# Two partition groups for the heads of a round, and tile-by-tile stacking of rounds 0 and 1

## The diff under test

Heads of tiles 2 and 3 are rotated by 64 partitions: the columns of the query and key weights and the biases are loaded in that order, so that round r takes group r of tiles 0 and 1 and group r+4 of tiles 2 and 3. Rounds 0 and 1 are sent tile by tile, all on SyncE's queue (round 1 went by ScalarE's queue), and rounds 2 to 7 in halves of two tiles, eight DMAs to a round in place of four. The projections of tile 3 are moved behind the first maxima, and each value projection is given as two half-products in steps 2 to 9.

```diff
-EARLY_TILES = (slice(0, 2), slice(2, 4))
-VALUE_STEPS = (1, 3, 4, 6)
+GROUP_SHIFT = (0, 0, 4, 4)
+HALF_TILES = (slice(0, 2), slice(2, 4))
+VALUE_STEP = 2
+VALUE_BANKS = (6, 7, 6, 4)
+EARLY_QK = 6
...
-        q_hi = at("q_hi", ra, [P, NJ, T], F32R)
-        q_lo = at("q_lo", ra + 8192, [P, NJ, T], F32R)
+        q_parts = at("q_parts", ra, [P, 2, NJ, T], F32R)
...
+        def group(j, r):
+
+            return (r + GROUP_SHIFT[j]) % HT
+
+        def shifted(j):
+
+            n = KD * GROUP_SHIFT[j]
+            return [(dst, src) for dst, src in ((slice(n, P), slice(0, P - n)), (slice(0, n), slice(P - n, P))) if dst.stop > dst.start]
...
+                if name in ("mbq", "mbk"):
+                    for j in range(NJ):
+                        for d, f in shifted(j):
+                            eng.dma_start(vec_rows[COL[name] + j:COL[name] + j + 1, d], src[j:j + 1, f]).then_inc(done, 16)
...
             def stack_rounds(b, after):
-                for tiles, done in zip(EARLY_TILES, stacked_early):
-                    sp.wait_ge(qk_lo.sem, qk_lo.at(b, 2 * tiles.stop))
-                    sp.wait_ge(qk_hi.sem, qk_hi.at(b, 2 * tiles.stop))
-                    stack_round(sp, 0, tiles, done)
-                for r in range(2, RING):
-                    stack_round(sp, r, slice(0, NJ), stacked[r])
-                for r in range(RING, HT):
-
-                    sp.wait_ge(scored.sem, scored.at(b, 2 * PER_ROUND * (r + 1 - RING)))
-                    stack_round(sp, r, slice(0, NJ), stacked[r % RING])
+                def stack_tiles(r, tiles):
+
+                    g = KD * group(tiles.start, r)
+                    n = (KD, 2, (tiles.stop - tiles.start) * T)
+                    k = k_parts[g:g + KD, :, tiles, :].rearrange("p a j t -> p a (j t)")
+                    for block in range(2):
+                        q = q_parts[g:g + KD, block, tiles, :].rearrange("p (a j) t -> p a (j t)", a=1).broadcast_to(n)
+                        for dst, src in ((QS, q), (KS, k)):
+                            at0 = ROW_PARTS + 2 * KD * block
+                            dst = dst[r % RING][at0:at0 + 2 * KD, tiles, :].rearrange("p j t -> p (j t)")
+                            sp.dma_start(dst.bitcast(F32), src.bitcast(F32)).then_inc(stacked[r % RING][tiles.stop - 1].sem, 16)
+
+                for j in range(NJ):
+                    sp.wait_ge(qk_lo.sem, qk_lo.at(b, 2 * j + 2))
+                    sp.wait_ge(qk_hi.sem, qk_hi.at(b, 2 * j + 2))
+                    stack_tiles(0, slice(j, j + 1))
+                    if j > 0:
+                        stack_tiles(1, slice(j - 1, j))
+                stack_tiles(1, slice(NJ - 1, NJ))
+                for r in range(2, HT):
+                    if r >= RING:
+
+                        sp.wait_ge(scored.sem, scored.at(b, 2 * PER_ROUND * (r + 1 - RING)))
+                    for tiles in HALF_TILES:
+                        stack_tiles(r, tiles)
...
-                act.wait_ge(qk_hi.sem, qk_hi.at(b, 2 * NJ))
-                act.wait_ge(qk_lo.sem, qk_lo.at(b, 2 * NJ))
-                stack_round(act, 1, slice(0, NJ), stacked[1])
-                for t in range(NT):
+                for t in range(2):
                     copy_values(t)
...
+                copy_values(2)
                 stack_max(0)
+                copy_values(3)
...
-                for n in range(2 * NJ):
+                for n in range(EARLY_QK):
                     low_part(n)
...
+                    if 0 < m <= 2 * NJ - EARLY_QK:
+                        low_part(EARLY_QK + m - 1)
...
-                for n in range(2 * NJ):
+                for n in range(EARLY_QK):
                     if n == NJ and before is not None:
                         pe.wait_ge(eo_added.sem, eo_added.at(before, 2 * TOP))
                     project_qk(n)
...
+                    if m < STEPS and i % (2 if g < 2 else 4) == 0:
+                        j = i // 2 if g < 2 else i // 2 + 1
+                        pe.wait_ge(stacked[g % RING][j].sem, stacked[g % RING][j].at(b, 4 * 16 * len([r for r in range(g % RING, g + 1, RING) if r < 2 or j % 2])))
...
-                    if m in VALUE_STEPS:
-                        values(VALUE_STEPS.index(m))
+                    if 0 <= m < 2 * NJ - EARLY_QK:
+                        project_qk(EARLY_QK + m)
+                    if VALUE_STEP <= m < VALUE_STEP + ND * NT:
+                        values((m - VALUE_STEP) // ND, (m - VALUE_STEP) % ND)
```

More of the change, by code:

```diff
@@ L187, in build @@
         y_den = at("y_den", ra + 28672, [P, ND, T])
-        q_hi = at("q_hi", ra, [P, NJ, T], F32R)
-        q_lo = at("q_lo", ra + 8192, [P, NJ, T], F32R)
+        q_parts = at("q_parts", ra, [P, 2, NJ, T], F32R)
         k_parts = at("k_parts", ra + 16384, [P, 2, NJ, T], F32R)
-        k_hi, k_lo = k_parts[:, 0, :, :], k_parts[:, 1, :, :]
         rv = region(NT * NJ * HT * (KD + 1) * 4)
@@ L304, in build, with stacks @@
         v_ones = count("v_ones", 1)
-        stacked = [count(f"stacked{s}", 4 * 16 * len(range(s or RING, HT, RING))) for s in range(RING)]
-        stacked_early = [count(f"stacked_early{i}", 4 * 16) for i in range(len(EARLY_TILES))]
+        def stacks(s, j):
+            return len([r for r in range(s, HT, RING) if r < 2 or j % 2])
+        stacked = [[count(f"stacked{s}{j}", 4 * 16 * stacks(s, j)) for j in range(NJ)] for s in range(RING)]
         max_mm = count("max_mm", 2 * STEPS)
@@ L351, in build, with vector_loads @@
         HW = 2 * P
[L353 to L362, removed]
+        def group(j, r):
[3 more added lines that the diff above has]
+            return [(dst, src) for dst, src in ((slice(n, P), slice(0, P - n)), (slice(0, n), slice(P - n, P))) if dst.stop > dst.start]
         def col(name, i):
             return COLS[:, COL[name] + i:COL[name] + i + 1]
+        def vector_loads(vectors):
+            return sum(sum(len(shifted(j)) for j in range(NJ)) if name in ("mbq", "mbk") else 1 for name, _ in vectors)
         def load_vectors(eng, vectors, done):
@@ L376, in load_vectors @@
                     src = mha_sources[name].rearrange("m h k -> (m h k)").rearrange("(j p) -> j p", p=P)
-                eng.dma_start(vec_rows[COL[name]:COL[name] + n, :], src).then_inc(done, 16)
+                if name in ("mbq", "mbk"):
+                    for j in range(NJ):
+                        for d, f in shifted(j):
+                            eng.dma_start(vec_rows[COL[name] + j:COL[name] + j + 1, d], src[j:j + 1, f]).then_inc(done, 16)
+                else:
+                    eng.dma_start(vec_rows[COL[name]:COL[name] + n, :], src).then_inc(done, 16)
         @block.sync
@@ L419, in stack_rounds @@
                     for slot in stacked:
-                        sp.wait_ge(slot.sem, slot.at(b, slot.per))
-                        sp.sem_inc(wait_carrier, 1)
+                        for head in slot:
+                            sp.wait_ge(head.sem, head.at(b, head.per))
+                            sp.sem_inc(wait_carrier, 1)
                     load_x(after)
@@ L438, in _ @@
             for m in range(M):
-                for dst, src in ((MWQ[:, m, :, :], mha_wq), (MWK[:, m, :, :], mha_wk), (MWV[:, :, m, :], mha_wv)):
+                for dst, src in ((MWQ, mha_wq), (MWK, mha_wk)):
                     v = src.rearrange("m (k p) h d -> m p k (h d)", p=P)
-                    sp.dma_start(dst, v[m, :, :, :]).then_inc(mha_loaded, 16)
+                    for half in range(NJ // M):
+                        at0 = half * P
+                        for d, f in shifted(m * (NJ // M) + half):
+                            sp.dma_start(dst[:, m, :, at0 + d.start:at0 + d.stop],
+                                         v[m, :, :, at0 + f.start:at0 + f.stop]).then_inc(mha_loaded, 16)
+                sp.dma_start(MWV[:, :, m, :], mha_wv.rearrange("m (k p) h d -> m p k (h d)", p=P)[m, :, :, :]).then_inc(mha_loaded, 16)
             sp.dma_start(MWO[:, :, :], mha_wo.rearrange("m h k d -> (m h k) d")
@@ L615, in high_part @@
                 def high_part(n):
-                    j, bias, dst = n // 2, ("mbq", "mbk")[n % 2], (q_hi, k_hi)[n % 2]
+                    j, bias, dst = n // 2, ("mbq", "mbk")[n % 2], (q_parts, k_parts)[n % 2]
                     act.wait_ge(qk_done.sem, qk_done.at(b, n + 1))
-                    act.activation(dst[:, j, :], PS[:, QK_BANKS[n], :], ACT.Identity, bias=col(bias, j)).then_inc(qk_hi.sem, 1)
+                    act.activation(dst[:, 0, j, :], PS[:, QK_BANKS[n], :], ACT.Identity, bias=col(bias, j)).then_inc(qk_hi.sem, 1)
                 def copy_values(t):
                     act.wait_ge(mv_done.sem, mv_done.at(b, t + 1))
-                    act.activation(V[:, t, :, 0:KD], PS[:, 6 + t % 2, :].rearrange("p (h k) -> p h k", k=KD),
+                    act.activation(V[:, t, :, 0:KD], PS[:, VALUE_BANKS[t], :].rearrange("p (h k) -> p h k", k=KD),
                                    ACT.Copy).then_inc(mv_copied.sem, 1)
@@ L891, in low_part @@
```

(40 more changed lines are left out.)

## The computation

```python
n1 = _ln(x, ln1_g, ln1_b)                      # x: (4, 512, 256) here
q = jnp.einsum('btd,mdhk->mbhtk', n1, mha_wq) + mha_bq[:, None, :, None, :]
kk = jnp.einsum('btd,mdhk->mbhtk', n1, mha_wk) + mha_bk[:, None, :, None, :]
v = jnp.einsum('btd,mdhk->mbhtk', n1, mha_wv) + mha_bv[:, None, :, None, :]
scores = jnp.einsum('mbhtk,mbhsk->mbhts', q, kk) / jnp.sqrt(jnp.float32(KD))
attn = jax.nn.softmax(scores, axis=-1)         # M=2 modules, 16 heads of KD=16
ctx = jnp.einsum('mbhts,mbhsk->mbthk', attn, v)
mha_out = jnp.einsum('mbthk,mhkd->mbtd', ctx, mha_wo) + mha_bo[:, None, None, :]
x = x + jnp.einsum('mbtd,bm->btd', mha_out, mha_probs)
```

## Baseline

| | us |
|---|---|
| median of 3 runs | 1071.91 (1070.05 to 1072.92) |
| the profiled execution, its own time | 1074.27 |
| span of the profiled execution | 1072.5 |
| TensorE busy (PE) | 941.9 (88%) |
| VectorE busy (DVE) | 648.9 (61%) |
| ScalarE busy (ACT) | 415.8 (39%) |
| DMA packets, bytes | 32038, 63.01 MB |
| mean granted TensorE clock | 0.943 |

### Its profile

The page is one execution under the profiler, slowest core; times in us unless marked ns, Lnnn a source line. Parts: engine busy times, 40 slices in busy tenths (PEclk is TensorE's granted clock), DMA queues, the critical chain, the costliest instruction groups (busy, mean ns, idle before and its releaser), DMA issues.

```text
span 1072.5 us, 11874 instructions
## 1 busy us (share of the span) xinstructions
PE 941.9 (88%) x3889; PEld 530.1 (49%) x3889; DVE 648.9 (61%) x1281; ACT 415.8 (39%) x789; POOL 113.7 (11%) x96
## 2 busy tenths in 40 slices
PE   5894779999999869999899978999999995999957
PEld 2443345545566425544656534554655643555425
DVE  4756468883834658884562747887472555888221
ACT  2010227765221216766221214767322121777521
POOL 6013000000221200000220300000022300000000
PEclk9987969999999979999999987999999996999969
DMA  9000567712200394841120084870220047581020
GB/s 289 17 0 1 82 76 77 86 40 79 79 1 1 51 126 47 86 71 33 49 79 1 20 109 55 85 110 2 79 79 1 0 74 104 56 85 22 2 79 20
DMA packets 32038, 63.01 MB, mean 59 GB/s; under 512 B 4542, under 2 KB 23780, under 8 KB 28388
## 3 DMA queue, kind: packets, MB, share of 16 engines
q1 hardware_dynamic: 29600, 57.44, 32.0%
q10 hardware_dynamic: 2180, 4.73, 3.1%
q0 software_dynamic: 192, 0.01, 0.0%
HBM read 25.99 MB, written 2.10 MB: 26 GB/s over the span
## 4 chain that ended last, share of the span: by engine, by line
PE 53%; issue 26%; DMA 7%; DVE 6%; POOL 4%; ACT 3%; SPq 2%; POOLq 0%; DVEq 0%; ACTq 0%
PE PS L1022 23%; PE PS L1172 9%; PE PS L1209 8%; PE PS L1185 8%; DMA KS<-k_parts 3%; DMA QS<-max_rows 2%; POOL rstd L475 2%; PE PS L1281 1%; SPq L362 1%; DVE nat L754 1%; DMA WO<-in_L_xattn_wo 1%; PE PS L1262 1%; DVE stats L733 1%; ACT PROB L663 1%; PE PS L1065 1%
## 5 line engine op out<-in xcount | busy, mean ns | idle before, releaser
L905 DVE TENSOR_REDUCE neg_max<-PS 128x1 f32<-128x512 f32 x512 | 324.3, 682 | 97.6 <-PE PS L1172 93.9
L663 ACT ACTIVATE PROB<-PS 128x512 f32<-128x512 f32 x512 | 271.1, 601 | 144.8 <-PE PS L1185 143.7
L1172 PE MATMUL PS<-KS,QS 96*128 96x512 f32 x384 | 178.6, 488 | 45.1 <-DMA KS<-k_parts 27.5
L1185 PE MATMUL PS<-QS,KS 98*128 98x512 f32 x384 | 157.5, 417 | 0.8 <-ACT PROB L663 0.8
L1172 PEld LDWEIGHTS PS<-KS,QS 96*128 96x128 f32 x384 | 79.1, 209 | 138.0 <-DVE neg_max L905 68.9
L1209 PE MATMUL PS<-PROB,V 128*17 128x512 f32 x1024 | 133.9, 598 | 4.3 <-DMA QS<-max_rows 4.3
L475 POOL TENSOR_TENSOR rstd<-var_eps,minus_half 128x2 f32<-128x2 f32 (+1 forms) x40 | 33.5, 838 | 722.9 <-DVE var_eps L743 722.9
L1185 PEld LDWEIGHTS PS<-QS,KS 98*128 98x128 f32 x384 | 76.1, 200 | 20.7 <-ACT PROB L663 8.8
L557 ACT ACTIVATE geluT<-PS 128x512 f32<-128x512 f32 x32 | 19.1, 597 | 129.4 <-PE PS L1022 129.4
L1022 PE MATMUL PS<-W,hT 128*128 128x256 f32 x256 | 56.2, 381 | 3.7 <-DVE hT L855 3.7
L1022 PE MATMUL PS<-actT,W 128*128 128x512 f32 x128 | 58.2, 615 | 1.1 <-ACT actT L594 1.1
(11 more groups left out here) (155 smaller groups left out, 1181.8 us busy)
## 6 DMA issues: line engine op xcount, KB each, us to landing
W<-in_L_xattn_w SPq DMA_DIRECT2D x8, 1024.0 KB, 7.7
KS<-k_parts SPq DMA_DIRECT2D x32, 256.0 KB, 8.4
QS<-q_hi SPq DMA_DIRECT2D x16, 256.0 KB, 4.6
QS<-q_lo SPq DMA_DIRECT2D x16, 256.0 KB, 8.6
KS_lent<-k_parts SPq DMA_DIRECT2D x16, 256.0 KB, 8.4
x_in<-in_x SPq DMA_DIRECT2D x4, 512.0 KB, 3.5
emb<-in_ctx SPq DMA_DIRECT2D x4, 512.0 KB, 7.9
KS<-k_parts SPq DMA_DIRECT2D x16, 128.0 KB, 5.0
```

What stands on the lines that cost most here:

```text
L663: act.activation(PROB[:, blk % 2, s % NJ, half, :], PS[:, SCORE_BANK + u % SCORE_BANKS, :], ACT.Exp, scale=KD ** -0.5).then_inc(exped.sem, 1)
L905: nc.vector.tensor_reduce(neg_max[:, g % 2, c:c + 1], PS[:, n % MAX_BANKS, :], AX.X, ALU.max, negate=True).then_inc(max_red.sem, 1)
L1172: pe.matmul(PS[:, n % MAX_BANKS, :], QS[slot][0:ROW_MAX, j, t * P:(t + 1) * P], KS[slot][0:ROW_MAX, j, :], start=True, stop=True).then_inc ...
L1185: pe.matmul(PS[:, SCORE_BANK + u % SCORE_BANKS, :], KS[slot][0:ROWS, j, st * P:(st + 1) * P], QS[slot][0:ROWS, j, :], start=True, stop=Tru ...
```

## Forecast, written ahead of the run

It took the stacking DMAs to bound each batch's opening of the attention stage: 9 us sooner, four batches 36 us, less a quarter and 1 us for bias loads, giving 1046 us, between 1034 and 1062.

## Measured

New time over old: 0.9627, so faster.

The kernel after took 1031.75 us in the median (four runs, 1030.19 to 1033.37), the kernel before 1071.99 us (four runs, 1070.05 to 1072.92): ratio 0.9627, 95% interval 0.9607 to 0.9647, or 40 us less. The predicted range ended at 1034, so the gain was larger than the range allowed.

A forecast was written before the change was run, and what follows sets the result against it.

The forecast's parts named there:

- the steady rounds: Rounds of the loop after the opening: same byte count, TensorE busy 15.00 of 15 us, so no change expected.
- the waits of the maxima products: Opening of the attention stage: maxima products stood 49.2 us behind the stacking DMAs, 14 times, or 12 us a batch.
- The undeducted sum: Opening of the attention stage: loop begins near 394, not 402.95, 9 us sooner; four batches give 36 us before deductions.
- the forecast first send: Opening: tile 0 can be sent once its low part is there, at 362.2, 3.4 us earlier than before.
- landing of tile 3: Opening: at 256 KB in some 2.4 us, tile 3 of round 0 lands near 381, just when TensorE reaches it.
- The maxima of round 0: Opening, VectorE: round 0's maxima end near 385.5, where they ended at 394.82 before.
- from there to the loop: Opening, from the end of round 0's maxima to the loop: the 8.3 us stay, so the loop begins near 394.
- The first maxima product: Opening, TensorE: first maxima product estimated at 369, where it started at 372.63 before.
- the quarter taken off: Opening: a quarter off the 36 us, for projection and value work hidden by stalls and for ScalarE's queue.
- the added bias loads: Start of the kernel: added bias loads take 1 us off the gain.
- The strongest rival: Late rounds: smaller transfers take 2.4 us each, eight need 19 us against 15 of compute; near 1105 us; slower overall 0.08.

## Review

### Why the prediction was right about the place and too small in the size

**The main cause.** The kernel is 40 us faster because the copies that stack the heads of rounds 0 and 1 no longer hold up the opening of the attention stage, the stretch from a batch's first query projection to its first score product: it fell from 47.1 to 36.3 us, four times. With nothing changed but round 1 sent behind round 0 by the same queue, that half landed in 6.8 us and the kernel before took 1053.51 us: that is 18.7 us of the gain. The finer pieces are the second part. Before, the last wait for round 0 was for two tiles, and its maxima ended 9.7 us after that wait (384.91 to 394.65); now it is for the last tile alone, and they end 3.6 us after it (373.25 to 376.80). Sending rounds 0 and 1 in halves of two tiles by the one queue took 1039.5 us and tile by tile 1030.52, 9 us less. TensorE's multiply waited 27.5 us for stacked heads over the kernel before and 7.7 us in the kernel after, and the granted clock over the first 62 us of a batch's attention stage rose from between 0.82 and 0.86 to between 0.89 and 0.97.

**Where the prediction placed the gain: right, in part by luck.** It said that the stacking DMAs bound the opening, that four batches give the same gain, and that the steady rounds would not change, as they keep their byte count. The loop took 408.0 us over four batches before and 408.1 after. But the reason given does not carry this: with the same bytes in the same pieces and the rotation by 64 partitions taken back, the loop took 417.4 us. It also put the waits of the maxima products for these DMAs at 12 us a batch (49.2 in all). That figure adds the waits of the multiply and of the weight load ahead of it, which stand still together; the multiply alone waited 27.5 us, 7 a batch. The forecast time was not worked out from it.

**The undeducted sum: a little small.** It put the opening of the loop 9 us earlier, 36 us in all. Measured are 10.9 us in batch 1 and 10.8 in the mean, 43 us. Counted from the first query projection of batch 1, the forecast first send (5.1 us) and landing of tile 3 (23.9) came true almost to the tenth. The maxima of round 0 ended 0.9 us sooner than forecast, and from there to the loop it took 7.7 us and not 8.3. The first maxima product came 2.0 us sooner than forecast, because TensorE went to it straight from its projections, with no wait for a DMA, but this bought nothing: with two more projections ahead of it, it started 3.4 us later, and the loop opened at the same time.

**The step that failed: the quarter taken off.** The prediction took 9 us off the 36 for projection and value work that the stalls had hidden and for ScalarE's queue, which would carry no traffic. The runs show no such loss. Putting all projections ahead of the maxima again gave 1030.52 us, and whole value products on top of it 1032.66. TensorE waits for tile 3 in the kernel after (1.98 us in batch 1), and this work stands in that wait; only with the value products whole is the wait gone, and the opening is then 1.0 us longer. Putting round 1 back on ScalarE's queue gave 1036.97 us, 3 to 5 us slower and not faster. What the second queue carries delays what TensorE needs first: the Trainium skill has this on its page "DMA: Bandwidth & Descriptors", section "Issuing engines are not separate DMA queues": DMAs of different engines run on the same 16 DMA engines and interleave; this trace agrees, with 12.2 against 6.8 us for the same four transfers. Without the quarter the forecast would have been 1037 us, inside the stated range and still 5 us too high, mostly by the opening that was sized too small.

**The start: within the spread of the runs.** The prediction took 1 us for the added bias loads. The transpose of the bias rows, which waits for the last bias load, moved from 11.90 to 14.38 us and the first projection of the kernel from 14.30 to 15.12. The first query projection of batch 0 came 2.5 us later than before (106.84), but at 105.8 to 106.2 us in four variants with the same loads, and at 107.0 in the one with fewer; what the loads cost is not settled by these runs.

**What the prediction did not price: the rotation.** It gave the two partition groups no term. Without them the kernel took 1046.29 us, 14.5 us more. Rounds 0 and 1 land as before, since issues 0.63 us apart set their pace, but the 128 KB pieces of the later rounds take longer (5.1 and 5.4 us to land against 4.6 and 4.9 in one of the four slots), the 16 KB of maxima rows wait behind them (23.8 us of TensorE's waits against 15.9), and behind these waits the first rounds of the loop run at a lower granted clock. In the profiles 9.4 us of this lie in the loop, which takes 417.4 us without the rotation and 408.0 in the kernel before, with its larger pieces and no rotation either. So most of what the rotation brings is a loss avoided that the rest of the change would have brought with it. The Trainium skill, page "SBUF — State Buffer", section "Door 1: The DMA port swizzle", says that 16 neighbouring partitions reach 4 of 16 ports, good for about 109 GB/s, and that 64 partitions further lie the other ports of the same clusters. The trace comes near the figure: in the kernel before with round 1 on SyncE's queue, two 256 KB pieces of one group were issued 2.58 us apart on a full queue, 102 GB/s. That the ports are the reason no run here isolates.

**The strongest rival: did not happen.** Twice as many pieces of half the size did not take as long each: the late rounds' eight pieces need 11.3 to 12.2 us, where four large ones needed 11.9 to 12.6. (The 1105 us given for it is not quite its sum: 4 us over sixteen late rounds on top of 1046 make 1110.)

**What stays open.** One path through the runs adds up: 18.7 us for the one queue (1072.2 to 1053.51), 14.0 us from there to the changed kernel with rounds 0 and 1 in halves (1039.5), 9.0 us for single tiles (1030.52). The 14 us hold the rotation, the halving of all rounds, the separate waits for the halves of round 1, the half-products and the new order of the value copies together; these were not run apart, nor was the rotation alone in the kernel before. One step of the order of need was left out as well: in batch 1 of the kernel after, tile 3 of round 0 is ready at 365.65 but is sent from 368.84 on, behind four pieces of round 1, and TensorE then waits 1.98 us for it. Sending all of round 0 first was not tried.

### What to carry to other kernels

A second DMA queue is not a free second path: here the two together moved more (169 GB/s against 110 to 119), but what was sent on the second delayed what was needed first. So send in order of need and in pieces as small as the first consumer can use; in this kernel pieces of 64 KB were already paced by their issue (0.63 us each), and smaller ones were not tried. When work is moved into a stretch in which an engine waits for data, do not charge it against the gain unless the new timeline, laid out step by step, shows that engine without a wait. A stall of TensorE can be paid twice, as the wait and as slower matmuls behind it (granted clock 0.50 for 6 us here), and a small transfer on the path (here 16 KB) has to be priced with the bulk traffic that it must pass.

### What the runs showed of the hardware

- Two queues together moved 169 GB/s (379 to 385 us of the kernel before); with one alone and full, windows of 10 us show 110 GB/s (383 to 393, kernel after without the rotation) to 119 GB/s (380 to 390, kernel after). The total rate rose, and yet the kernel with two queues was the slower one, since the added bytes were those of round 1.
- The transfer of 16 KB of maxima rows took 4.9 us from issue to the wait's end beside 128 KB pieces with two partition groups, 5.9 us beside 128 KB pieces of one group (383.43 to 389.31), and 6.6 us beside 256 KB pieces (kernel before with round 1 on SyncE's queue). In the kernel before it took 5.0 us: there the last piece of the bulk traffic had been issued 3.4 us ahead of it.
- A lower clock can outlast the wait in front of it: in the kernel after without the rotation the second round of batch 3 had no gap in TensorE's work and a granted clock of 0.80; it took 15.3 us where it takes 12.8 at the high clock. In the other three batches that round took 12.7 to 12.8 us.
